# Interaction network on one core: layer 1 with product blocks as the stationary operand, in fp32 throughout, and field picks paired on array halves

## What was changed

The product blocks (128 columns each) are now loaded as TensorE's weights and the 128 x 128 layer-1 weights are streamed, all in fp32, so that x1 comes out turned in PSUM and one copy takes it to `x1t`. The rounding to high and low, the turn and the first copy of x1 are gone. The small chunk holds 16 pairs in rows 32 to 64 and contracts over those rows alone. Pairs are assigned so that a chunk in UPPER takes its second factor from `x3` rows 0 to 63 and one in LOWER from rows 64 to 127; such picks contract over 64 rows and are issued in pairs. There are four pick banks for all eight picks.

```diff
-SPLIT = (0, 1, 3, 4)
-SMALL_ROWS = (32, 64, 96)
+SMALL_ROWS = slice(32, 64)
+UPPER, LOWER = (0, 3, 5), (1, 4, 6)
+ZS = 4
...
             def pick(s, c):
-                n = CHUNKS * s + c
-                if n >= AHEAD:
-                    pe.wait_ge(made, n - AHEAD + 1)
-                nc.tensor.matmul(z_ps[n % AHEAD][:, :], select[:, 1 + c, :], x3[:, s % 2, :],
+                half = slice(0, 64) if c in UPPER else slice(64, P) if c in LOWER else slice(0, P)
+                to = SMALL_ROWS if c == SMALL_AT else slice(0, P)
+                nc.tensor.matmul(z_bank(c)[to, :], select[half, 1 + c, to], x3[half, s % 2, :],
                                  start=True, stop=True).then_inc(picked, 1)
...
             def layer1(s, c):
-                if c == SMALL_AT:
-                    pe.wait_ge(small_low, s + 1)
-                    last = nc.tensor.matmul(x1_ps[:, :], ws_h[:, c, :], small[:, s % 2, :], start=start, stop=stop)
-                elif c in SPLIT:
-                    pe.wait_ge(split_low, split_count(n) + 1)
-                    i = split_count(n) % len(SPLIT)
-                    nc.tensor.matmul(x1_ps[:, :], ws_h[:, c, :], high[:, i, :], start=start, stop=False)
-                    nc.tensor.matmul(x1_ps[:, :], ws_l[:, c, :], high[:, i, :], start=False, stop=False)
-                    last = nc.tensor.matmul(x1_ps[:, :], ws_h[:, c, :], low[:, i, :], start=False, stop=stop)
-                else:
-                    pe.wait_ge(made, n + 1)
-                    last = nc.tensor.matmul(x1_ps[:, :], ws_a[:, c, :], products[:, n % RING, :],
-                                            start=start, stop=stop)
+                n, rows = CHUNKS * s + c, SMALL_ROWS if c == SMALL_AT else slice(0, P)
+                wait_made(s, c)
+                if c == 0 and s:
+                    pe.wait_ge(x1t_ready, s)
+                for g in range(BLOCKS):
+                    last = nc.tensor.matmul(x1t_ps[:, g * P:(g + 1) * P], products[rows, n % RING, g * P:(g + 1) * P],
+                                            ws_a[rows, c, :], start=c == g == 0, stop=c == CHUNKS - 1,
+                                            skip_group_check=True)
                 last.then_inc(used, 1)
-            def turn_x1(s):
...
             for s in range(STEPS):
                 pick_first(s)
-                for c in range(AHEAD):
-                    pick(s, c)
+                pick(s, 0)
+                pick(s, 1)
+                pick(s, 2)
                 fill(s, 0)
-                if s:
-                    turn_x1(s - 1)
+                wait_made(s, 0)
                 pick(s, 3)
+                pick(s, 4)
                 fill(s, 1)
-                pick(s, 4)
                 fill(s, 2)
                 if s:
                     multiply_layers(s - 1, 0)
+                wait_made(s, 2)
+                pick(s, 5)
+                pick(s, 6)
                 layer1(s, 0)
-                pick(s, 5)
                 fill(s, 3)
...
                 layer1(s, 1)
-                pick(s, 6)
...
-            def copy_x1(s):
-                nc.scalar.copy(x1[:, s % 2, :], x1_ps[:, :]).then_inc(x1_ready, 1)
             def copy_x1t(s):
-                act.wait_ge(x1_turned, s + 1)
+                act.wait_ge(used, CHUNKS * (s + 1))
-                nc.scalar.copy(x1t[:, s % 2, :, :].rearrange("p g n -> p (g n)"), work_ps[:, :]
+                nc.scalar.copy(x1t[:, s % 2, :, :].rearrange("p g n -> p (g n)"), x1t_ps[:, :]
                                ).then_inc(x1t_ready, 1)
...
             # ScalarE: round_high is gone; VectorE: take_low is gone (5 of each per step)
```

More of the change, by code:

```diff
@@ L8 @@
 F32 = mybir.dt.float32
-F32R = mybir.dt.float32r
 BF16 = mybir.dt.bfloat16
@@ L39 @@
 SMALL_AT = 2
-SMALL = PRODUCTS - (CHUNKS - 1) * P
+SMALL = 16
 FULL = [c for c in range(CHUNKS) if c != SMALL_AT]
-SPLIT = (0, 1, 3, 4)
-SMALL_ROWS = (32, 64, 96)
+SMALL_ROWS = slice(32, 64)
 SMALL_FIELDS = [(32 + i) % NF for i in range(SMALL)]
-AHEAD = 3
+FREE_ROWS = 38, 42
+TOP = 2 * SLOTS
+UPPER, LOWER = (0, 3, 5), (1, 4, 6)
+ZS = 4
+PICKS = 1 + CHUNKS
 RING = 7
@@ L66, in pair_rows @@
     fields[0:32] = np.arange(32)
-    for at in SMALL_ROWS:
-        fields[at:at + SMALL] = SMALL_FIELDS
+    fields[32:32 + SMALL] = SMALL_FIELDS
     free = np.flatnonzero(fields < 0)
[L70 to L87, removed]
@@ L88, in pair_rows @@
-    products = []
[L89 to L93, removed]
-            else:
-                products += [(at + SMALL_FIELDS.index(m), SMALL_AT, m, p) for at in SMALL_ROWS]
+    fields[free] = ([TOP - 1 - i % TOP for i in range(FREE_ROWS[0])] +
+                    [TOP + i % (NF - TOP) for i in range(FREE_ROWS[1])])
@@ new lines, in pair_rows, with places, put @@
+    rows = [np.flatnonzero(fields == m) for m in range(NF)]
+    room = {(m, part): len(rows[m]) * len(part) for m in range(NF) for part in (UPPER, LOWER)}
+    room |= {(m, (SMALL_AT,)): 1 for m in SMALL_FIELDS}
+    taken = {place: [] for place in room}
+    def places(pair):
+        for m, p in {pair, pair[::-1]}:
+            yield m, UPPER if p < TOP else LOWER
+            if m in SMALL_FIELDS:
+                yield m, (SMALL_AT,)
+    def put(pair, seen):
+        for place in sorted(places(pair)):
+            if place in seen:
+                continue
+            seen.add(place)
+            if len(taken[place]) < room[place]:
+                taken[place].append(pair)
+                return True
+            for other in list(taken[place]):
+                if put(other, seen):
+                    taken[place].remove(other)
+                    taken[place].append(pair)
+                    return True
+        return False
@@ L96, in pair_rows @@
+    for m in range(NF):
+        for p in range(m, NF):
+            assert put((m, p), set())
+    products = []
+    for (m, part), pairs in taken.items():
+        spots = [(row, c) for row in rows[m] for c in part]
+        if part == (SMALL_AT,):
+            spots = [(32 + SMALL_FIELDS.index(m), SMALL_AT)]
+        products += [(row, c, m, pair[1] if pair[0] == m else pair[0]) for (row, c), pair in zip(spots, pairs)]
     return fields, products
@@ L133, in build @@
         ws_b = sb("ws_b", [P, CHUNKS, NO])
-        ws_h = sb("ws_h", [P, CHUNKS, NO], F32R)
-        ws_l = sb("ws_l", [P, CHUNKS, NO], F32R)
         w1_sb = sb("w1_sb", [P, NF, NO])
@@ L148, in build @@
         products = sb("products", [P, RING, COLS])
-        high = sb("high", [P, len(SPLIT), COLS], F32R)
-        low = sb("low", [P, len(SPLIT), COLS], F32R)
-        small = sb("small", [P, 2, COLS], F32R)
         xb = sb("xb", [P, 2, BLOCKS, OWNERS, NM])
-        x1 = sb("x1", [P, 2, COLS])
         x1t = sb("x1t", [P, 2, BLOCKS, NO])
@@ L159, in build @@
         y = sb("y", [1, BATCH])
-        z_ps = [bank(f"z_ps{i}", COLS) for i in range(AHEAD)]
-        work_ps = bank("work_ps", COLS)
-        x1_ps = bank("x1_ps", COLS)
+        z_ps = [bank(f"z_ps{i}", COLS) for i in range(ZS)]
+        x1t_ps = bank("x1t_ps", COLS)
         l2_ps = bank("l2_ps", COLS)
@@ L195, in build @@
         made = sem("made")
[L196 to L199, removed]
         used = sem("used")
-        x1_ready = sem("x1_ready")
-        x1_turned = sem("x1_turned")
         x1t_ready = sem("x1t_ready")
@@ L215, in build, with z_bank @@
         WEIGHT_LOADS = 8
-        def split_count(n):
-            return n // CHUNKS * len(SPLIT) + sum(c < n % CHUNKS for c in SPLIT)
+        def z_bank(c):
+            return z_ps[(1 + c) % ZS]
         def top_layers_in(s):
@@ L279, in pick_first @@
                 pe.wait_ge(turned, s + 1)
-                nc.tensor.matmul(work_ps[:, :], select[:, 0, :], x3[:, s % 2, :],
+                nc.tensor.matmul(z_bank(-1)[:, :], select[:, 0, :], x3[:, s % 2, :],
                                  start=True, stop=True).then_inc(first_picked, 1)
             def pick(s, c):
-                n = CHUNKS * s + c
-                if n >= AHEAD:
-                    pe.wait_ge(made, n - AHEAD + 1)
-                nc.tensor.matmul(z_ps[n % AHEAD][:, :], select[:, 1 + c, :], x3[:, s % 2, :],
+                half = slice(0, 64) if c in UPPER else slice(64, P) if c in LOWER else slice(0, P)
@@ L288, in pick, with wait_made @@
+                to = SMALL_ROWS if c == SMALL_AT else slice(0, P)
+                nc.tensor.matmul(z_bank(c)[to, :], select[half, 1 + c, to], x3[half, s % 2, :],
                                  start=True, stop=True).then_inc(picked, 1)
+            def wait_made(s, c):
+                pe.wait_ge(made, CHUNKS * s + c + 1)
             def layer1(s, c):
-                n = CHUNKS * s + c
-                start, stop = c == 0, c == CHUNKS - 1
+                n, rows = CHUNKS * s + c, SMALL_ROWS if c == SMALL_AT else slice(0, P)
+                wait_made(s, c)
@@ L293, in layer1 @@
                 if c == 0 and s:
-                    pe.wait_ge(x1_ready, s)
-                if c == SMALL_AT:
```

(81 more changed lines are left out.)

## The program it belongs to

```python
# B = 1024 samples, 39 fields, D = 16; W0: [39*39, 128], W1: [39*128, 128]
e = stack([tbl_f[ids[:, f]] for f in range(39)], axis=1)      # [1024, 39, 16]
X0 = Xi = e
for W in (W0, W1):
    z = einsum('bmd,bnd->bdmn', X0, Xi).reshape(B, 16, -1)
    Xi = einsum('bdp,po->bod', z, W)                           # [1024, 128, 16]
    res.append(Xi)
z = sum(concatenate(res, axis=1), axis=-1)                     # [1024, 256]
h = maximum(concatenate([z, dense_ctx], 1) @ W_top1 + b_top1, 0)   # [1024, 512]
h = maximum(h @ W_top2 + b_top2, 0)                                # [1024, 256]
y = h @ W_top3
```

## The kernel as it stood

| | busy us | share of span |
|---|---|---|
| span (profiled execution's own time 476.81 us) | 475.0 | |
| PE, matmuls | 437.5 | 92% |
| PEld, weight loads | 288.3 | 61% |
| VectorE (DVE) | 321.1 | 68% |
| ScalarE (ACT) | 232.0 | 49% |
| GpSimd (POOL), 320 gathers | 307.1 | 65% |

### One profiled run, no edit

The page is one execution under the profiler, slowest core; times in us unless marked ns, Lnnn a source line. Parts: engine busy times, 40 slices in busy tenths (PEclk is TensorE's granted clock), DMA queues, the critical chain, the costliest instruction groups (busy, mean ns, idle before and its releaser), DMA issues. The chain is left out here.

```text
span 475.0 us, 6894 instructions
## 1 busy us (share of the span) xinstructions
PE 437.5 (92%) x2398; PEld 288.3 (61%) x2436; DVE 321.1 (68%) x522; ACT 232.0 (49%) x437; POOL 307.3 (65%) x324
## 2 busy tenths in 40 slices
PE   4477798999999999999999999999999999999997
PEld 1133444676466656666567656676566665666696
DVE  3375788778887873778787774587787775477500
ACT  1233555555645553455555554455555555455422
POOL 6777777777777777777777777777777777200000
PEclk9799799999999999999999999999999999999999
DMA  4029000000000000000000000000000000000000
GB/s 146 6 55 269 9 7 8 6 7 7 8 7 7 8 7 8 7 9 6 8 7 8 6 9 6 8 6 8 7 8 7 7 7 7 3 1 2 0 1 0
DMA packets 13852, 8.40 MB, mean 18 GB/s; under 512 B 6517, under 2 KB 11898, under 8 KB 13818
## 3 DMA queue, kind: packets, MB, share of 16 engines
q0 software_dynamic: 10240, 2.58, 6.2%
q1 hardware_dynamic: 3578, 5.39, 4.0%
HBM read 7.94 MB, written 0.00 MB: 17 GB/s over the span
## 5 line engine op out<-in xcount | busy, mean ns | idle before, releaser
L271 POOL DMA_INDIRECT emb<-in_tables,rows_at x320 | 307.1, 960 | 99.8 <-issue 97.2
L606 DVE TENSOR_TENSOR products<-z_ps,first 128x512 f32<-128x512 f32 x224 | 150.9, 686 | 23.7 <-PE z_ps L287 20.6
L621 DVE TENSOR_TENSOR low<-products,high 128x512 fp32r<-128x512 f32 x128 | 88.4, 690 | 36.2 <-ACT high L484 32.9
L484 ACT CAST high<-products 128x512 fp32r<-128x512 f32 x128 | 79.4, 621 | 27.5 <-DVE products L606 27.5
L353 PEld LDWEIGHTS l_ps<-prod,w_sb 128*128 128x128 f32 x624 | 79.8, 192 | 4.6
L353 PE MATMUL l_ps<-prod,w_sb 128*128 128x128 f32 x624 | 80.3, 275 | 0.5
L287 PE MATMUL z_ps<-x,select 128*128 128x512 bf16 x194 | 66.4, 395 | 6.6 <-DVE x L596 4.4
L301 PE MATMUL x_ps<-high,ws_h 128*128 128x512 f32 x128 | 62.7, 490 | 0.7 <-DVE low L621 0.7
L505 ACT COPY prod<-prod_ps 128x640 f32<-128x640 f32 x64 | 44.4, 694 | 38.3 <-PE prod_ps L337 38.3
L306 PE MATMUL x_ps<-products,ws_a 128*128 128x512 f32 x128 | 60.5, 594 | 0.0
L337 PE MATMUL prod_ps<-xb,x1t 64*128 64x160 f32 x512 | 52.7, 325 | 2.9 <-DVE products L606 1.1
(11 more groups left out here) (56 smaller groups left out, 387.2 us busy)
## 6 DMA issues: line engine op xcount, KB each, us to landing
emb<-in_tables,rows_at POOLq DMA_INDIRECT x320, 2.3
weights<-in_wt SPq DMA_DIRECT2D x2, 512.0 KB, 10.1
select_f<-in_select SPq DMA_DIRECT2D x1, 512.0 KB, 3.3
ws_a<-in_w0a SPq DMA_DIRECT2D x1, 448.0 KB, 4.5
ws_b<-in_w0b SPq DMA_DIRECT2D x1, 448.0 KB, 5.6
idx<-in_ids SPq DMA_DIRECT2D x1, 140.0 KB, 5.5
eye<-in_eye SPq DMA_DIRECT2D x1, 64.0 KB, 3.1
dense_sb<-in_dense SPq DMA_DIRECT2D x1, 64.0 KB, 6.3
```

The lines of the kernel that those rows point to most:

```text
L271: pool.indirect_dma_start(emb[0:rows, s % EMBS, j, :], None, tables, bass.IndirectOffsetOnAxis(ap=rows_at[0:rows, s, j:j + 1].bitcast(U32) ...
L484: nc.scalar.copy(high[:, i % len(SPLIT), :], products[:, n % RING, :]).then_inc(split_high, 1)
L606: nc.vector.tensor_tensor(products[:, n % RING, :].rearrange("p (b d) -> p b d", d=D), z_ps[n % AHEAD][:, :].rearrange("p (d b) -> p b d", ...
L621: nc.vector.tensor_tensor(low[:, i % len(SPLIT), :], products[:, n % RING, :], high[:, i % len(SPLIT), :], ALU.subtract).then_inc(split_lo ...
```

## On the chip

The edit cost 7.3% of the run time.

The changed kernel took 513.63 us (median of 4 runs, 509.19 to 514.63) against 478.16 us for the kernel before (4 runs): a ratio of 1.073, 95% interval 1.069 to 1.077. It is 35 us slower, where 476 us was forecast.

What follows compares the result with a forecast made beforehand. TensorE was taken to bound mid-run, gathers the first steps. Twenty long steps +0.1 us each, three short -0.2 each, three top steps -3 in all, tail -1: about -2.5 us, so 476 us, range 468 to 487.

Steps and rivals of the forecast that it cites:

- TensorE bounds the long steps, and relief for VectorE and ScalarE is worth little there: Steps with layer-2 products: TensorE limits them; dropping five subtractions, five roundings and a copy gains little; 12.5 to 12.8 us.
- Layer 1 goes from 5.9 us with its turn to 6.2 us (28 products at 0.223 us): TensorE per step: chunks 5.4 us plus turns 0.5 us give way to fp32 products of 6.2 us, +0.4 us.
- The paired picks save 0.6 us, and all passages cost 0.1 us each, 0.2 to 0.4 us a step: TensorE per step: three pairs side by side save 0.6 us; switches between half, narrow and full array take back 0.2 to 0.4.
- The strongest way to a loss: halves that do not overlap and a narrow chunk that drains, +0.5 us a step, 488 us: Long steps: no overlap and array drains make each 0.5 us longer, total 488 us; chance of slower overall 0.35.
- Short steps at 11.0 to 11.3 us: Three steps without layer-2 products: from 11.36 us, held by VectorE, to TensorE-bound 11.0 to 11.3 us, -0.2 us each.
- Top steps about 1 us shorter: Three steps holding the top layers: they lose waits, about 1 us each, -3 us in all.
- The tail 1 us shorter: End of the kernel: loses one turn and one copy, about 1 us.

## Review

### Why the prediction was wrong

It put no change to a small gain (476 us, range 468 to 487), on the ground that TensorE's work in a step would stay equal, and the kernel took 513.6 us. Two causes carry the loss, shown by taking each alone. A step is 32 samples; a long one, with 13 layer-2 products, takes 12.53 us before and 13.77 after, a short one, without them, 11.36 and 11.99.

1. **Full precision for all chunks: +22 us.** The kernel before with nothing changed but fp32 in all seven chunks took 501.1 us against 478.8. TensorE bounds the steps, and fp32 streamed in 512 columns takes 0.90 to 0.96 us a chunk against 0.81 for three fp32r matmuls and a quarter of a microsecond for the small chunk: +0.98 us in a long step.
2. **The small chunk on 32 rows: +18.5 us.** The changed kernel with this chunk over all 128 rows took 495.1 us; about 14 us of the difference is 0.5 us a step, most of the rest a shorter fall of the granted TensorE clock in one step. A matmul on 32 rows streams no faster (entries 0.11 us apart on 32 rows and on 128), and entering and leaving the narrow rows costs 0.2 us each. Six more such passages a step, with the same matmuls, cost 1.16 us a step; the same reordering on the full array cost nothing in these steps.

Against these stand the two gains: holding the product blocks, which spares the turn and a copy of x1, gave 4.4 us together with the new order (496.7 us with all picks and chunks on full rows, against 501.1 us for fp32 in the old form); and two picks side by side on half the rows each, 0.15 us in a long step. In one long step: 0.98 (full precision) - 0.13 (form and order) - 0.15 (paired picks) + 0.54 (narrow chunk) = 1.24 us, the 13.77 - 12.53 us measured.

The steps of the prediction, one by one:

- *TensorE bounds the long steps, and relief for VectorE and ScalarE is worth little there.* Right: they lost 102 and 111 us of work, and the long step grew.
- *Layer 1 goes from 5.9 us with its turn to 6.2 us (28 products at 0.223 us).* This term failed, and is the largest part of the miss: +0.4 us was forecast, +1.3 measured. Before it was 5.84 us; after it was 7.13. The 0.223 us is a rate inside a run of like products. The groups here are broken up by picks and by products on 64 and 40 rows, and with picks and chunks on full rows they measured 6.65 us; the narrow chunk and a passage behind a pair of picks made it 7.13. Working from 13 products in a row hid the breaks.
- *The paired picks save 0.6 us, and all passages cost 0.1 us each, 0.2 to 0.4 us a step.* This failed too. The pairs do overlap, but the eight picks took 1.58 us of a long step, before 1.86, and the layer-2 products around them grew by 0.3 us. A pair takes 0.32 us to the next start, two full picks 0.45, and the first two entries behind a pair start 0.21 us apart instead of 0.11. A passage costs 0.2 us, twice the forecast, and the change adds several to a step, around the pairs, the small pick and the narrow chunk. No row was given for the 0.1 us, and the trace of the kernel before shows about 0.2: where its full-row products (starts 0.11 us apart) give way to products on 64 rows (pairs of entries, 0.13 us apart), the last full entry starts 0.21 us before the first pair, and the second pair 0.24 us after it:

  ```profile
  260.06 0.28 PE L353 MATMUL l_ps<-prod,w_sb 128*128 128x128 f32 x1
  260.27 0.54 PE L337 MATMUL prod_ps<-xb,x1t 64*128 64x160 f32 x4
  ```

  The Trainium skill, "TensorEngine Tiling (Array Packing)", Key Properties, says that changing the tiling mode drains TensorE, and gives no price; the trace agrees, with 0.19 us a passage.
- *The strongest way to a loss: halves that do not overlap and a narrow chunk that drains, +0.5 us a step, 488 us.* The narrow chunk was the right suspect and cost that 0.54 us alone; the halves overlap; and the fp32 term, the largest, was not seen as a risk.
- *Short steps at 11.0 to 11.3 us.* They took 11.99. They did not become TensorE's: its own work in one is about 10.5 us, and it waits 1.09 and 0.38 us for the step's first products, which VectorE makes once ScalarE has copied the first pick. The forecast had no term for that wait.
- *Top steps about 1 us shorter.* They were 0.8 us longer (22.77 against 22.0), and the first of them 7.1 us longer, since the granted clock fell from 2.4 to 1.2 GHz for about 13 us (6.4 us of time). TensorE had waited twice for ScalarE just before, 0.24 and 0.56 us, but the same waits stand in the two other top steps, where the clock stayed full. The profiles of both kernels with full picks, and that of the alternating kernel with the small chunk over all rows, had no fall there. What brings it on is open.
- *The tail 1 us shorter.* It was 0.8 us longer (39.6 against 38.8 us).

### What to carry to other kernels

Where TensorE bounds, count the changes of row range between neighbouring matmuls and charge each about 0.2 us before calling a narrow or paired matmul cheap: padding with zero weights to the full array was 18 us faster here than the small one, 14 of them in the steps and the rest mostly from the clock. Take the cost of a new matmul from a place in the trace with the same neighbours, not from the middle of a long run of like ones. And relief of engines that are not the bound pays for nothing: full precision in the old form took about 200 us of work off VectorE and ScalarE together, and the kernel was 22 us slower.

### What the runs showed of the hardware beyond that

- The entries of fp32 matmuls on 32 rows and on 128 rows start 0.11 us apart within a run of the same form; at a change of rows there are two gaps of 0.21 us, one on each side of the first entry.
- With alternating rows TensorE was "busy" by the profile all the time (2.00 of 2.00 us), and yet the granted clock went from 2.4 to 1.2 GHz at the end of the alternating stretch, in 3 of 23 steps without top layers and 2 of 3 with them, in one run; the same alternation on full rows had no such fall in its one run. So a busy share of 100% did not keep the clock up; that the alternation brings the fall on is likely, not shown.
